# Attention loop of a two-layer token tower: products for the maxima in two pairs behind the score pairs, the turning back behind the turning, and VectorE's steps in another order

## The diff under test

On TensorE, `turn_back` of i-1 moves ahead of all score pairs, right behind `turn_on`. As it writes bank 7, from which L510 reads the maxima, it gets a wait for `m_ready` of i. The products for the maxima 0 and 1 stand together behind the score pairs 0 and 1, the products 2 and 3 behind the pairs 2 and 3. On VectorE, `finish` comes first, then all four maxima, then the low part, then the statistics as before. ScalarE, GpSimd and the DMAs are unchanged.

```diff
@@ VectorE, attention, body @@
                 def body(i, par):
-                    if has(i + 1):
-                        low_parts(s, i + 1, 1 - par)
-                        maxima(s, i + 1, 1 - par, range(2))
-                    else:
-                        meanwhile()
                     if not known(i) or i >= 1:
                         finish(i - 1, 1 - par)
                     if has(i + 1):
-                        maxima(s, i + 1, 1 - par, range(2, NT))
+                        maxima(s, i + 1, 1 - par, range(NT))
+                        low_parts(s, i + 1, 1 - par)
+                    else:
+                        meanwhile()
                     moments_on(s, after, i + 5, 1 - par)
@@ TensorE, attention, body @@
                     turn_on(s, after, i + 2, par)
+                    if not known(i) or i >= 1:
+                        pe.wait_ge(s.m_ready, i + 1)
+                        turn_back(s, before, i - 1, 1 - par)
                     if not has(i + 1):
                         pe.wait_ge(s.ql_ready, NSEQ)
                         early()
...
                     scores(i, par, 1)
                     if has(i + 1):
                         scores_for_max(i + 1, 1 - par, 0)
-                    if not known(i) or i >= 1:
-                        turn_back(s, before, i - 1, 1 - par)
+                        scores_for_max(i + 1, 1 - par, 1)
                     scores(i, par, 2)
-                    if has(i + 1):
-                        scores_for_max(i + 1, 1 - par, 1)
                     scores(i, par, 3)
                     if has(i + 1):
                         scores_for_max(i + 1, 1 - par, 2)
```

## The program it belongs to

```python
h = _L0_tok_ref(x, L0_tok_token_W, L0_tok_pe)
h = h + _L0_attn_ref(_layernorm(h, axis=-1), L0_attn_Wq, L0_attn_Wk)
h = h + _L0_ffn_ref(_layernorm(h, axis=-1), ...)      # one of 16 experts, chosen by position
h = h + _L1_attn_ref(_layernorm(h, axis=-1), ...)
h = h + _L1_ffn_ref(_layernorm(h, axis=-1), ...)      # two of 8 experts, chosen by a gate

def _L0_attn_ref(x, Wq, Wk):                          # layer 1: biases, and Wv, Wo behind
    q = jnp.einsum('bnd,ed->bne', x, Wq)
    k = jnp.einsum('bnd,ed->bne', x, Wk)
    sim = jnp.einsum('bid,bjd->bij', q, k) * scale
    attn = jax.nn.softmax(sim, axis=-1)
    out = jnp.einsum('bij,bjd->bid', attn, x)
    return out
```

## Baseline

| | |
|---|---|
| median of 3 runs | 923.12 us (922.04 to 924.87) |
| the profiled execution: its time, its span | 922.11 us, 920.3 us |
| clock of TensorE in it | 1.00 of full speed in both attentions |
| attention, first layer: first to last `spread_max` but one | 69.6 to 272.74 us, 30 iterations |
| attention, second layer, the same | 402.1 to 611.65 us, 31 iterations |
| busy share of the span | PE 96%, DVE 65%, ACT 63%, POOL 42% |

### Its profile

One profiled execution on the slowest core, in us unless ns is written; L12 is line 12 of the kernel. 1 busy time (PEld: TensorE's weight loads), 2 busy tenths in 40 slices (PEclk: granted clock), 3 DMA queues, 4 the chain that ended last, 5 costly groups with the idle time before them and its releaser, 6 DMA issues.

```text
span 920.3 us, 21834 instructions
## 1 busy us (share of the span) xinstructions
PE 883.9 (96%) x6184; PEld 627.8 (68%) x6198; DVE 601.5 (65%) x2605; ACT 576.7 (63%) x1196; POOL 386.7 (42%) x528
## 2 busy tenths in 40 slices
PE   4789999999999999989999999999999999999998
PEld 3666667666666666756667667667777777777775
DVE  5967777777878989977777777873343434344321
ACT  2346666666666666656666666676666666666664
POOL 1224444444348888834434444343333232323200
PEclk9989999999999999999999999999999999999999
DMA  4000000000002222200000000000000000000000
GB/s 105 2 2 1 1 0 0 0 0 0 2 1 59 69 74 70 76 1 1 1 0 0 0 0 1 1 1 7 19 11 17 11 17 11 17 11 17 12 18 18
DMA packets 18995, 15.13 MB, mean 16 GB/s; under 512 B 5762, under 2 KB 18946, under 8 KB 18946
## 3 DMA queue, kind: packets, MB, share of 16 engines
q1 hardware_dynamic: 18946, 14.52, 5.6%
HBM read 10.32 MB, written 4.19 MB: 16 GB/s over the span
## 4 chain that ended last, share of the span: by engine, by line
PE 83%; DVE 12%; issue 2%; ACT 1%; DMA 1%; DVEq 0%; POOL 0%; SPq 0%; ACTq 0%
PE bank L1259 13%; PE bank L1074 13%; PE bank L1239 7%; PE bank L1040 7%; PE bank L1240 6%; PE bank L987 5%; DVE nmax L752 5%; PE bank L1065 5%; PE bank L1066 5%; PE bank L1012 3%; PE bank L1151 3%; PE bank L1053 2%; PE bank L1029 2%; PE bank L1030 2%; PE bank L1019 1%
## 5 line engine op out<-in xcount | busy, mean ns | idle before, releaser
L752 DVE TENSOR_REDUCE nmax<-bank 128x1 fp32r<-128x512 f32 x256 | 170.4, 687 | 45.7 <-PE bank L1040 45.3
L373 POOL TENSOR_TENSOR XS<-XN,XS 128x252 fp32r<-128x252 f32 x128 | 97.8, 764 | 202.3 <-ACT XS L415 202.3
L355 POOL TENSOR_TENSOR rstd<-VE,half 128x4 f32<-128x4 f32 x128 | 129.4, 1011 | 107.8 <-DVE VE L672 107.7
L517 ACT ACTIVATE PT<-bank 128x512 f32<-128x512 f32 x256 | 145.9, 596 | 40.2 <-PE bank L1066 33.3
L367 POOL TENSOR_TENSOR XN<-XC,rstd 128x252 f32<-128x252 f32 x128 | 78.1, 610 | 182.4 <-PE bank L1074 182.3
L575 ACT ACTIVATE PT<-bank 128x512 f32<-128x512 f32 x256 | 132.5, 604 | 4.9 <-PE bank L1240 4.1
L488 ACT ACTIVATE OT<-bank 128x256 f32<-128x256 f32 x96 | 36.9, 384 | 152.3 <-PE bank L1074 102.2
L1074 PE MATMUL bank<-PT,XN 128*64 128x256 f32 x1024 | 124.6, 385 | 0.0
L1259 PE MATMUL bank<-PT,W 128*64 128x256 f32 x1024 | 124.4, 385 | 0.0
L1040 PE MATMUL bank<-X,QH 128*128 128x512 f32 x252 | 105.6, 420 | 7.1 <-DVE nmax L752 0.7
L1065 PE MATMUL bank<-QH,X 128*128 128x512 f32 x256 | 112.2, 438 | 0.0
(11 more groups left out here) (144 smaller groups left out, 1486.4 us busy)
## 6 DMA issues: line engine op xcount, KB each, us to landing
WR<-experts SPq DMA_DIRECT2D x64, 129.0 KB, 2.0
out<-H SPq DMA_DIRECT2D x32, 128.0 KB, 1.7
W<-pack SPq DMA_DIRECT2D x5, 252.5 KB, 4.1
W<-pack SPq DMA_DIRECT2D x1, 251.5 KB, 4.8
W<-pack SPq DMA_DIRECT2D x1, 243.0 KB, 5.4
tk<-tokens SPq DMA_DIRECT2D x1, 64.0 KB, 4.4
route_sb<-route SPq DMA_DIRECT2D x1, 0.2 KB
```

The lines of the kernel that those rows point to most:

```text
L355: pl.tensor_tensor(rstd[:, par, :], VE[:, par, :], half[:, :], ALU.pow).then_inc(sigma_done, 1)
L517: sc_.activation(PT[:, par, kt, :], bank[4 + kt % 2][:, :], ACT.Exp, scale=SCALE).then_inc(s.e_ready, 1)
L752: v.tensor_reduce(nmax[:, par, t:t + 1], bank[first + t % 2][:, :], axis=AX, op=ALU.max, negate=True).then_inc(s.max_ready, 1)
```

## Forecast, written ahead of the run

TensorE, busy 96%, was taken as the bound, with product 3 waiting for maximum 1. Terms -6.0 - 0.7 + 0.45 + 0.8 = -5.45 took the profiled 922.11 to 916.7, median 917.7 us; range 913.5 to 923.5.

## Timing with the edit

Run time went down by 0.63%.

The changed kernel takes 917.32 us (median of 6 runs, 915.6 to 920.33), the kernel before 923.79 us (6 runs, 922.04 to 924.87). The ratio is 0.9937, with a 95% interval of 0.9924 to 0.9949: faster by 0.5 to 0.8%. The profiled execution took 916.65 us with a span of 914.8 us, against 922.11 and 920.3 before.

The account below looks back on a forecast made before the run.

Parts of the forecast that it names:

- One sign named as wrong: On VectorE, maximum 0 with no idle time before it was to show the forecast wrong.
- the other feeder: `finish` ahead of maximum 0 on VectorE: claimed to let go 0.04 us before product 0 lets maximum 0 start.
- The constant of 2.38 us: From the end of maximum 1 to the next iteration on TensorE: claimed fixed, so an earlier maximum shortens the iteration equally.
- rival "more": At `spread_max`: its line is a real wait, so maximum 3 early gives 6 us more, 911.7 us; chance 0.08.
- the line of 20.7 us: Wait view's line on `spread_max`, 51 places, naming VectorE's maxima: claimed no wait, as a tiling-mode change drains TensorE.
- The two ends: Iteration 31 of each attention: claimed losses of 0.45 us in the first and 0.8 us in the second.
- by twice 0.45: End of the second attention: the table load, behind the masks, claimed to move only with the scores, by this much.
- The gate delay: Second attention's iteration 31: VectorE's gate work starts only behind `finish`, so the products turning its masks come 1.6 us later.
- 0.7 for both: Iteration 0 of both attentions, without `finish` or turning back: the whole 0.36 us may be won in each.
- "no change": Start of maximum 0: added wait and `finish` costs, or a late low part, eat the gain; 922 to 924 us; chance 0.20.
- "slower": Addition of `finish` meets GpSimd's L356 and takes longer; mostly near 931 us, some 942 in full overlap; chance 0.12.
- one step worth 0.10: Regular iterations: maximum 1 ends at 548.49, not 548.59, saving 0.10 us each, 6.0 us over 60.

Follow-up runs that it names:

- the fourth experiment: Kernel before, with only product 1 for the maxima moved directly behind product 0, ahead of the turning back; VectorE in the old order: 901.13 us, ratio 0.9739.
- the first experiment: Changed kernel with VectorE's order of before (low part, two maxima, `finish`, two maxima); TensorE as changed: 919.5 us against 924.73, ratio 0.9934.
- the fifth experiment: Changed kernel with the turning back of iteration 31 alone at its old place behind score pair 1 on TensorE: 920.67 us, one run.
- the second experiment: Kernel before with the changed VectorE order (`finish`, all four maxima, low part), TensorE as before: 995.88 us, ratio 1.0759.
- the third: Changed kernel with product 1 for the maxima put back behind score pair 2, turning back still early: 941.64 us, ratio 1.0169.

## Looking back

### Why the prediction was right, and where it was not

**The iteration.** The steps held one by one: product 3 released by maximum 1 and loading 4.31 in ("some 4.3"), maximum 0 by its product's end, the reciprocal released by the turning back behind 0.83 us of idle time, the addition at 0.42, the low part done 0.31 us ahead of `spread_max`, an iteration of 6.63 ("6.65"). One sign named as wrong showed all the same: in 44 of the 60 iterations, this one among them, maximum 0 has no idle time before it in the view. It begins 0.04 us behind the end of its product (here 541.44 + 0.39) in every one, so the product does release it. How near the other feeder stands, the addition's start shows: in the kernel before, the next maximum follows it by 0.34 us, here by 0.35 to 0.49, 0.40 on average, so that `finish` was 0.01 to 0.14 us ahead ("0.04"). The sign was no sign, since VectorE begins an instruction before the one ahead has ended in the view (541.87 against 541.52 + 0.42). The constant of 2.38 us behind the maximum, 2.33 behind the load, stood in four kernels (2.31 to 2.33).

**The rival "more".** It said that `spread_max` waits for maximum 3 and that 6 us lie there. Maximum 3 now ends 0.91 us ahead, where before it ended 550.91 against 550.97, and the hole is still 0.39, now put down to nothing waited for. In the fourth experiment, with maximum 3 some 0.2 ahead, it is 0.39 too. So the line of 20.7 us was a label in all but a hundredth of a microsecond each time (on average the hole is 0.391 before and 0.385 now, away from the loop's branch), and the earlier trace rows were read rightly. The Trainium skill, "TensorEngine Tiling (Array Packing)", Key Properties, says that a change of tiling mode drains TensorE; the trace agrees, with a hole of 0.39 us at that step, away from the branch, wherever maximum 3 ends 0.05 to 0.9 ahead of it.

**A term that I missed.** Thirty iterations gave 3.93 and 3.74, not 3.0. Most of the rest lies where TensorE's loop branches, behind every fourth iteration. The weight loads there, of the kernel before and of the changed one:

```profile
537.41 0.21 PEld L1053 LDWEIGHTS bank<-IR,nmax 128*1 128x1 f32 x4 [0.47 <-issue]
```

```profile
532.25 0.20 PEld L1051 LDWEIGHTS bank<-IR,nmax 128*1 128x1 f32 x4 [0.39 <-issue]
```

Before, the hole ahead of `spread_max` is 0.47 there, and the two iterations around a branch took 6.83 and 6.80 where the others took 6.75; in the changed kernel it is 0.39 and all take 6.62 to 6.66. There are four such branches in each attention, and the loop's first iteration took 6.84: that makes 8 times 0.13 and twice 0.09, some 1.2 us of the 1.7. The others gained 0.107 and not 0.10, which over 60 makes 0.4. In the first experiment, with maximum 3 again only 0.05 ahead, the hole at the branch is 0.47 again; in the fourth, with maximum 3 some 0.2 ahead, 0.39. So at the branch TensorE did wait for maximum 3, and a part of the rival "more" is true there: 8 times 0.08, some 0.6 us. My reading is that the register work at the loop's turn comes behind that wait and ahead of the load; the experiments show that the distance of maximum 3 decides it, not which instruction takes the time. The 0.05 of the iteration behind a branch lies elsewhere, as the hole at its end is 0.39 in both kernels and as the fourth experiment, with maximum 3 out of the way, has it too (6.45 against 6.38); its cause stays open.

**The two ends.** I took 0.45 us for the first attention's last iteration and 0.8 for the second's, the latter between the move of the scores and that of VectorE's gate work behind `finish`. Both lost the same (0.95 and 0.88), and the gate work has no part in it. With VectorE's old order, gate work first, the end still took 309.51 us (first experiment); with TensorE's old order it took 308.64 (fourth). The first score pair in iteration 31 of the first attention, kernel before, and TensorE there in the changed kernel:

```profile
273.90 0.43 PE L1065 MATMUL bank<-QH,X 128*128 128x512 f32 x1
```

```profile
270.56 0.71 PE L1010 MATMUL bank<-W,OT 128*128 128x130 f32 x4 [0.24 <-ACT Q L510]
...
271.59 0.39 PE L1063 MATMUL bank<-QH,X 128*128 128x512 f32 x1
...
272.89 0.50 PE L1063 MATMUL bank<-QH,X 128*128 128x512 f32 x1 [0.24 <-ACT PT L517]
```

There is no `project` in this iteration, so the turning back is reached before `m_ready` and waits 0.24 us. Both it and the `early` products now lie behind that signal and ahead of the scores: the first pair starts 2.10 us behind `spread_max` (269.49) and not 1.16 (272.74). At its old place the turning back filled the time in which pair 2 waits for an exponential; now pair 2 stands idle there for 0.24, so nothing comes back, and `values` begins 4.56 us behind `spread_max` and not 3.65. The 0.45 that I took for the move of the `early` products was half of it. The turning back's own time was the other half, and here I had put it at nothing, though the step on the second attention has both ("by twice 0.45"). There, in the changed kernel, the masks and the table load:

```profile
610.43 0.40 PE L1221 MATMUL bank<-IB,MK 128*128 128x128 bf16 x4 [0.52 <-DVE MK L876]
...
611.07 1.28 ACT L566 ACT_TABLE_LOAD   x1
```

From `spread_max` (605.31, before 611.65) the masks come 1.57 us later than in the earlier trace rows, as reckoned, but the table load only 0.90, and the end is late by that. The gate delay was real, but hidden beneath the table load; the fifth experiment shows it uncovered.

**Iteration 0.** I took 0.7 for both and 0.49 came. With the pairing alone they took 7.52 and 6.21, 0.83 less than before; what the changed order gives back there was not followed further. The first attention's iteration 0 is the longer one: the granted clock in it is 0.50 (1.2 GHz) for 3.4 us, in both kernels, behind idle stretches of TensorE of some 0.7 and 0.8 us. In the profiled execution of the first experiment the second attention has such a stretch too, behind idle stretches of some 0.6 us, and its iteration 0 took 7.60 us instead of 6.27: that is a part of why that execution is longer than the changed kernel's.

**The rivals "no change" and "slower".** Neither came. L356 ended at 541.57, 0.05 behind the addition's start (the statistics ended 1.00 us into the iteration and not at the reckoned 0.9), and the rival decided only from 0.29 (547.12 against 546.83). The collision is real all the same: in the second and the fifth experiment, where the addition met L373, it took 0.55 and 0.88 instead of 0.42. The Trainium skill, "SBUF — State Buffer", Who interferes with whom, says that a VectorE instruction with two SBUF inputs contends with a GpSimd instruction that reads SBUF; the trace agrees, with those two times.

**What the forecast left standing.** I read the turning back ahead of the pairs and the pairing as one step worth 0.10. They are two: in a regular iteration the pairing wins 0.36, the early turning back loses 0.25. In the fourth experiment product 0 starts 2.13 us into the iteration, in the changed kernel 2.54. By that 0.41 maximum 1 ends later (3.85 and 4.26). That it costs only 0.25 leaves 0.16 for slack: in the fourth experiment product 3 starts behind product 2 in any case.

### What to carry to other kernels

Where one engine feeds another's chain of steps, put the two feeding products side by side and as early as they can stand, and let the work that has slack stand behind them: here that order alone is worth 2.6%, four times what the whole change gave. Split a change that moves several things and time each move, since a gain and a loss of like size hide each other. An idle time put down to a semaphore that arrived just before its end may have another cause: look for the same hole where nothing is waited for.

### What the runs showed of the hardware that I had not expected

Even a small VectorE instruction can be held up by GpSimd. The add of 128x4 (L672), whose two inputs lie in SBUF, took 0.16 us in the earlier trace rows, and in the second experiment 0.30, from 579.41 to 579.71, while L367 ran from 579.09 to 579.70. The two timelines of that kernel:

```profile
579.41 0.30 DVE L672 TENSOR_TENSOR VE<-VE,MV 128x4 f32<-128x4 f32 x1
```

```profile
579.09 0.61 POOL L367 TENSOR_TENSOR XN<-XC,rstd 128x252 f32<-128x252 f32 x1 [4.00 <-PE bank L1072]
```

One idle stretch of TensorE of 2.7 us was followed by a granted clock of 0.57 over 4 us (fifth experiment). The first 62 us, which no edit touches, differ by up to 3.3 us between executions (61.6 to 64.9): in the two longest, the third and the fifth experiment, the granted clock there is 0.94 and not 0.97, with TensorE at 1.2 GHz in a second stretch. Why a given execution has that stretch stays open, as do the 0.88 us between the two kernels' starts in the first table.
